# Input projection of a selective-scan block: three products of split operands in place of plain float32, from tile 5 on

### Which function is being tuned?

```python
# x: (128, 128, 512), t_emb: (128, 1024), d_inner = 1024, d_state = 16, all float32
xr, gate = split(x @ W_in.T, 2, axis=-1)          # W_in: (2048, 512)
xr = xr + t_emb[:, None, :]
xc = silu(causal_depthwise_conv4(xr, W_conv) + b_conv)
xn = layernorm(xc) * ln_g + ln_b
Bm, Cm, dt = split(xn @ W_xproj.T, 3, axis=-1)
dt = tanh(dt @ W_dt.T + b_dt) * 0.01
A = -tanh(A_log)
Ad = 1.0 + dt * A
Bd = Bm * minimum(norm(xn, axis=-1, keepdims=True), 1.0)
# per step: h = clip(h * ad + bd * xn_t, -10, 10);  y_t = c_t @ h
y = scan(...) + D * xn
out = x + (y * silu(gate)) @ W_out.T
```

### Which lines change?

From tile 5 on (chunks 4 to 7, slots of tiles 5 to 12) the products of the input projection are done as high*high + high*low + low*high in F32R. The weights' four quarters are split once, one a tile in tiles 1 to 4: ScalarE writes the high part into yt_hi and GpSimd the low part into yt_lo, and both are stored to an internal DRAM tensor `win_parts` (4 MB in all). The SBUF of `win` becomes a ring of two slots, each a quarter in both parts, loaded from `win_parts` slot by slot (2 x 2 x 512 KB a tile). Chunks 4 to 7 are loaded into xt[0] alone and split by ScalarE into chunk_hi (memory of xt[1]) and by GpSimd into chunk_lo (memory of xt[0]) (`in_place_of`). In ScalarE's order finish_rows stands ahead of high_part, in GpSimd's the residual's addition stands behind the second convolution in even tiles, and in SyncE's the gate's load stands ahead of the residual's.

```diff
@@ -36,6 +36,8 @@
 NPROJ = 3 * DS
 PAIRS = ITEMS // 2
 QUIET = TILES - TPC - 1
+SPLIT = 4
+FIRST_SPLIT_TILE = TPC * SPLIT - 3
 HROWS = P // 2
 QROWS = P // SETS_G
 
...
@@ -74,6 +76,12 @@
     return T // TPC + 1 + T % TPC, 2 - 2 * (T % TPC)
 
 
+def last_part(T, slot):
+
+    f, q = chunk_part(T - 1)
+    return f, q + slot
+
+
 BANK_ORDERS = bank_orders()
 
 
...
@@ -107,7 +121,7 @@
             return ctx.enter_context(nc.semaphore(name))
 
 
-        win = sb("win", [P, KI // 2, KD, CH])
+        win, ring = in_place_of("ring", "win", [P, KI // 2, KD, CH])
         wg_hi = sb("wg_hi", [P, KD, DI], F32R)
         wg_lo = sb("wg_lo", [P, KD, DI], F32R)
         wo_hi = sb("wo_hi", [P, KI, DM], F32R)
...
@@ -127,7 +141,12 @@
         expo = sb("expo", [P, 3])
         wdt = sb("wdt", [DS, DS])
 
-        xt = [sb(f"xt{b}", [P, KD, CH]) for b in range(2)]
+        xt, chunk_parts = [], []
+        for b, part in enumerate(("low", "high")):
+            raw, split = in_place_of(f"chunk_{part}", f"xt{b}", [P, KD, CH])
+            xt.append(raw)
+            chunk_parts.append(split)
+        chunk_lo, chunk_hi = chunk_parts
         xg_hi = sb("xg_hi", [P, KD, P], F32R)
         xg_lo = sb("xg_lo", [P, KD, P], F32R)
         tap0 = sb("tap0", [P, KI, SEQS, TS * TPC])
...
@@ -309,14 +334,34 @@
                 if f == 2:
                     sp.wait_ge(quarter_ready, 4)
                 elif f > 2:
-                    sp.wait_ge(*filled("xr", f - 2, 3))
-                sp.dma_start(xt[f % 2][:], xT[f]).then_inc(xt_loaded[f % 2], 16)
+                    sp.wait_ge(*filled("xr", f - 2 if f <= SPLIT else f - 1, 3))
+                b = f % 2 if f < SPLIT else 0
+                sp.dma_start(xt[b][:], xT[f]).then_inc(xt_loaded[b], 16)
+
+            def store_parts(q):
+                for part, (source, ready) in enumerate(((yt_hi, win_high), (yt_lo, win_low))):
+                    sp.wait_ge(ready, q + 1)
+                    sp.dma_start(win_parts[:, q, part].bitcast(F32), source[:].bitcast(F32).rearrange("p k x -> p (k x)")).then_inc(parts_stored, 16)
+
+            def load_ring(T, slot):
+
+                f, q = chunk_part(T)
+                q += slot
+                if T == FIRST_SPLIT_TILE:
+                    sp.wait_ge(*filled("xr", SPLIT - 1, 2 * slot + 1))
+                    sp.wait_ge(win_low, 2 * slot + 2)
+                    sp.wait_ge(parts_stored, 32 * (slot + 1))
+                else:
+                    sp.wait_ge(*filled("xr", *last_part(T, slot)))
+                for part in range(2):
+                    sp.dma_start(ring[:, 2 * slot + part].bitcast(F32).rearrange("p k x -> p (k x)"), win_parts[:, q, part].bitcast(F32))\
+                        .then_inc(ring_loaded[slot], 16)
 
             def load_gate(T):
                 if T < QUIET:
                     wait_above_zero(sp, yg_done, 2 * T)
                 else:
-                    sp.wait_ge(*filled("xr", 6, 3))
+                    sp.wait_ge(*filled("xr", CHUNKS - 1, 3))
                     if T >= QUIET + 2:
                         sp.wait_ge(xg_low, T - 1)
                 sp.dma_start(gate_x(T), xgate[T]).then_inc(gate_x_loaded(T)[0], 16)
...
@@ -398,16 +443,26 @@
                 low_parts(0, u)
             for T in range(TILES):
                 U, V = T + 1, T - 1
+                if 0 < T < QUIET:
+                    load_gate(T)
                 if V >= 0:
                     load_residual(V)
-                if 0 < T < QUIET:
-                    load_gate(T)
+                if T == 0:
+                    load_chunk(2)
                 if QUIET <= U < TILES:
                     load_gate(U)
-                if T % TPC == 0 and T // TPC + 2 < CHUNKS:
+                if FIRST_SPLIT_TILE <= U < QUIET:
+                    load_ring(U, 0)
+                if T > 0 and T % TPC == 0 and T // TPC + 2 < CHUNKS:
                     load_chunk(T // TPC + 2)
                 if U < TILES:
                     stack_first(U)
+                if 1 <= T <= KI // 2:
+                    store_parts(T - 1)
+                if U == FIRST_SPLIT_TILE:
+                    load_ring(U, 1)
+                if FIRST_SPLIT_TILE < U < QUIET:
+                    load_ring(U, 1)
                 if V >= 0:
                     store(V)
                 if U < TILES:
...
@@ -422,9 +477,19 @@
                 bank, _ = bank_use("xr", f, q)
                 if part == 0:
                     wait_above_zero(pe, *vacant("xr", f, q))
-                    if q in (0, 2):
+                    if q == 0 and f >= SPLIT:
+                        pe.wait_ge(chunk_low, f - SPLIT + 1)
+                    elif q in (0, 2) and f < SPLIT:
                         pe.wait_ge(xt_loaded[f % 2], 16 * (f // 2 + 1))
-                for kd in range(KD):
+                    if f >= SPLIT:
+                        pe.wait_ge(ring_loaded[q % 2], 32 * (2 * (f - SPLIT) + q // 2 + 1))
+                if f >= SPLIT:
+                    high, low = (ring[:, 2 * (q % 2) + i, :, part * P:(part + 1) * P] for i in range(2))
+                    for kd in range(KD):
+                        for w, x in ((high, chunk_hi), (high, chunk_lo), (low, chunk_hi)):
+                            mm = nc.tensor.matmul(wb[bank][:, part * CH:(part + 1) * CH], w[:, kd, :], x[:, kd, :],
+                                                  start=(kd == 0 and w is high and x is chunk_hi), stop=(kd == KD - 1 and w is low))
+                for kd in range(KD if f < SPLIT else 0):
                     mm = nc.tensor.matmul(wb[bank][:, part * CH:(part + 1) * CH], win[:, q, kd, part * P:(part + 1) * P],
                                           xt[f % 2][:, kd, :], start=(kd == 0), stop=(kd == KD - 1))
                 if part == 1:
...
@@ -819,6 +884,8 @@
 
             def copy_yg(h, V):
                 act.wait_ge(yg_turned, 2 * V + h + 1)
+                if 1 <= V <= KI // 2 and h == 0:
+                    act.wait_ge(parts_stored, 32 * V)
                 src = py[:, h * HALF:(h + 1) * HALF].rearrange("p (k x) -> p k x", k=4)
                 nc.scalar.activation(yt_hi[:, 4 * h:4 * h + 4, :], src, ACT.Copy).then_inc(yt_high, 1)
 
...
@@ -842,6 +909,15 @@
                                              ACT.Copy).then_inc(cf_copied, 1)
                 act.wait_ge(cf_copied, 2 * PAR * (U + 1))
                 act.sem_inc(bank_free[bank], 1)
+
+            def high_win(q):
+                act.wait_ge(*filled("ou", q))
+                wait_above_zero(act, parts_stored, 32 * q)
+                nc.scalar.activation(yt_hi[:].rearrange("p k x -> p (k x)"), win[:, q].rearrange("p k x -> p (k x)"), ACT.Copy).then_inc(win_high, 1)
+
+            def high_chunk(f):
+                act.wait_ge(xt_loaded[0], 16 * (f - SPLIT + 3))
+                nc.scalar.activation(chunk_hi[:], xt[0][:], ACT.Copy).then_inc(chunk_high, 1)
 
             def high_wo(i):
                 act.wait_ge(wo_loaded[i], 16)
...
@@ -906,13 +982,17 @@
                     silu_tile(T + 2)
                 scale_taps(q, f)
                 high_gate_x(T)
+                square(U)
                 scale_last(q + 1, f)
-                square(U)
+                finish_rows(U)
                 high_part(U)
-                finish_rows(U)
                 scale_taps(q + 1, f)
+                if T % 2 == 0 and SPLIT <= T // 2 + 2 < CHUNKS:
+                    high_chunk(T // 2 + 2)
                 copy_out(V)
                 silu_gate(0, T)
+                if T <= KI // 2:
+                    high_win(T - 1)
                 high_coefs(U)
                 copy_coefs(U)
                 if T % 2 == 0:
...
@@ -1031,6 +1111,15 @@
                 for h in halves:
                     cols = slice(h * HALF, (h + 1) * HALF)
                     nc.gpsimd.tensor_tensor(dx[V % 2][:, cols], dx[V % 2][:, cols], sg[:, cols], ALU.mult).then_inc(yg_done, 1)
+
+            def low_win(q):
+                pool.wait_ge(win_high, q + 1)
+                nc.gpsimd.tensor_tensor(yt_lo[:].rearrange("p k x -> p (k x)"), win[:, q].rearrange("p k x -> p (k x)"),
+                                        yt_hi[:].bitcast(F32).rearrange("p k x -> p (k x)"), ALU.subtract).then_inc(win_low, 1)
+
+            def low_chunk(f):
+                pool.wait_ge(chunk_high, f - SPLIT + 1)
+                nc.gpsimd.tensor_tensor(chunk_lo[:], xt[0][:], chunk_hi[:].bitcast(F32), ALU.subtract).then_inc(chunk_low, 1)
 
             def low_wo(i):
                 pool.wait_ge(wo_high, i + 1)
...
@@ -1109,8 +1198,17 @@
                 low_gate_x(T)
                 convolve(q, f)
                 low_part(U)
-                add_residual(V)
+                if T % 2 == 1:
+                    add_residual(V)
+                    if T <= KI // 2:
+                        low_win(T - 1)
                 convolve(q + 1, f)
+                if T % 2 == 0:
+                    if T <= KI // 2:
+                        low_win(T - 1)
```

(20 more changed lines are left out.)

### Where does the old version spend its time?

One profiled execution on the slowest core, in us unless ns is written; L12 is line 12 of the kernel. 1 busy time (PEld: TensorE's weight loads), 2 busy tenths in 40 slices (PEclk: granted clock), 3 DMA queues, 4 the chain that ended last, 5 costly groups with the idle time before them and its releaser, 6 DMA issues.

```text
span 632.4 us, 10689 instructions; the slowest of 8 cores (628.3 to 632.4 us)
## 1 busy us (share of the span) xinstructions
PE 600.5 (95%) x3520; PEld 370.2 (59%) x3520; DVE 473.8 (75%) x746; ACT 343.9 (54%) x831; POOL 407.7 (64%) x366
## 2 busy tenths in 40 slices
PE   3997899999999999999999999999999999999996
PEld 3885456656566665656555665656565665554544
DVE  0749786675767869787878878787868878999874
ACT  1247628357385665938485665838484755362301
POOL 5446755947658586777958586777858587646300
PEclk9867778888889999999999999999999999999999
DMA  8832211122121312112121312123121312222201
GB/s 219 293 100 72 96 52 51 50 85 82 43 77 53 107 60 82 60 69 96 66 83 53 116 53 80 60 72 96 63 80 55 113 42 77 66 84 77 81 13 50
DMA packets 32263, 50.99 MB, mean 81 GB/s; under 512 B 9408, under 2 KB 11072, under 8 KB 32208
## 3 DMA queue, kind: packets, MB, share of 16 engines
q1 hardware_dynamic: 32208, 50.31, 23.5%
HBM read 20.91 MB, written 4.19 MB: 40 GB/s over the span
## 4 chain that ended last, share of the span: by engine, by line
PE 74%; DVE 8%; ACT 6%; issue 6%; POOL 4%; DMA 1%; SPq 0%; DVEq 0%; ACTq 0%; POOLq 0%
PE py L525 16%; PE wb L428 13%; PE wb L565 13%; PE wb L478 10%; PE px L510 7%; DVE st L1227 5%; POOL dx L1033 3%; PE px L440 3%; PE wb L451 2%; PE py L539 2%; ACT cf L841 2%; ACT xn L763 2%; PE wb L459 1%; PE wb L497 1%; DMA wdt<-in_w_dt 1%
## 5 line engine op out<-in xcount | busy, mean ns | idle before, releaser
L1227 DVE CUSTOM_DVE_ANT_0 st<-px,st,lim 128x1024 f32<-128x1024 f32 x254 | 329.4, 1338 | 82.7 <-PE px L510 82.1
L525 PE MATMUL py<-st,lhc 128*32 128x512 f32 x1024 | 127.8, 618 | 2.8 <-issue 2.2
L428 PE MATMUL wb<-xt,win 128*128 128x256 f32 x416 | 106.5, 407 | 1.6 <-DVE q L1140 0.9
L969 POOL TENSOR_TENSOR tap<-tap,later 128x512 f32<-128x512 f32 x78 | 94.5, 1212 | 4.1
L428 PEld LDWEIGHTS wb<-xt,win 128*128 128x128 f32 x416 | 79.8, 200 | 18.9 <-issue 5.7
L510 PE MATMUL px<-stack,cf 32*128 32x512 f32 x512 | 77.3, 506 | 6.6 <-DVE st L1227 4.6
L841 ACT ACTIVATE cf<-wb 64x512 fp32r<-64x512 f32 x64 | 37.9, 593 | 49.0 <-PE wb L497 47.8
L743 ACT ACTIVATE later<-wb,early_consts 128x256 f32<-128x256 f32 x156 | 64.2, 507 | 0.0
L510 PEld LDWEIGHTS px<-stack,cf 32*128 32x128 f32 x512 | 31.0, 186 | 55.8 <-issue 35.6
L525 PEld LDWEIGHTS py<-st,lhc 128*32 128x32 f32 x1024 | 27.5, 111 | 59.5 <-issue 58.5
L478 PE MATMUL wb<-wg_hi,xg_hi 128*128 128x512 f32 x128 | 57.5, 449 | 2.4 <-ACT xn L798 1.4
(11 more groups left out here) (143 smaller groups left out, 1009.6 us busy)
## 6 DMA issues: line engine op xcount, KB each, us to landing
stack<-xhi SPq DMA_DIRECT2D x256, 64.0 KB, 1.9
stack<-xn SPq DMA_DIRECT2D x256, 32.0 KB, 1.8
xt<-in_xT SPq DMA_DIRECT2D x8, 512.0 KB, 4.6
res<-in_xtok SPq DMA_DIRECT2D x16, 256.0 KB, 2.9
out<-res SPq DMA_DIRECT2D x16, 256.0 KB, 2.3
sg<-in_xgate SPq DMA_DIRECT2D x13, 256.0 KB, 2.9
win<-in_w_in SPq DMA_DIRECT2D x4, 512.0 KB, 9.3
st<-in_w_gate SPq DMA_DIRECT2D x4, 512.0 KB, 14.3
```

The lines of the kernel that those rows point to most:

```text
L428: mm = nc.tensor.matmul(wb[bank][:, part * CH:(part + 1) * CH], win[:, q, kd, part * P:(part + 1) * P], xt[f % 2][:, kd, :], start=(kd == ...
L525: mm = nc.tensor.matmul(py[sg_ * QROWS:(sg_ + 1) * QROWS, h * HALF:(h + 1) * HALF], lhc[T % 2][:, sg_, u, :], state(u, s, g)[:, h * HALF:( ...
L969: nc.gpsimd.tensor_tensor(acc, acc, later[q % 2][tap - 1][:, :, :, 0:n].rearrange("p k n x -> p (k n) x"), ALU.add)\
L1227: nc.vector._custom_dve(ADD_SAT, out=state(u, s, g), in0=px[g][:], in1=before, s0=lim[T % 2][:, 0, col:col + 1], s1=lim[T % 2][:, 1, col:c ...
```

### How long did it take before?

| | us |
|---|---|
| device time, median of 3 | 635.25 |
| the profiled execution | 634.19 |
| its span on the slowest core (cores 628.3 to 632.4) | 632.4 |
| TensorE busy in the span | 600.5 (95%) |
| VectorE busy | 473.8 (75%) |
| GpSimd busy | 407.7 (64%) |
| ScalarE busy | 343.9 (54%) |
| products of the input projection in the tiles (L428), 416 records | 106.5 |
| a chunk's load (512 KB) from issue to landing, median | 4.6 |
| ScalarE, copy of 128x1024 to the high part (L818), one | 1.06 |
| GpSimd, subtraction of 128x1024 (L1020), one | 2.40 |
| DMA moved | 50.99 MB, mean 81 GB/s |

### What did the forecast say?

TensorE was taken to bound tiles 5 to 12: 12 us saved, 3 lost in first halves, 1 off in each of three tiles and 1 for tiles 1 to 4, net 5 to 6 us faster, 629.5 us, range 623 to 637.

### Faster or slower?

New time over old: 0.9896, so faster.

Over its runs beside the kernel before, the change took 628.24 us (median of 9) against 634.57 (median of 10); the ratio is 0.9896, 95% interval 0.9883 to 0.9909. By the ratio that is 1.04% or 6.6 us faster (the two medians are 6.3 us apart). This ratio and all that follow are taken over fast runs alone: three of the 9 (626.74, 651.79 and 667.16 us) are marked slow, since one die showed a lower granted clock than the other and took over 1% longer. The profiled execution took 626.87 us, its slowest core 625.1 (before 632.4); the granted clock was the same in the two profiled executions (0.940 to 0.949 by core, before 0.943 to 0.947).

A forecast was written before the change was run, and what follows sets the result against it.

The forecast's parts named there:

- TensorE is what tiles 5 to 12 wait for: From about 180 to 540 us the kernel waits for TensorE, busy 69.34 us of a 70 us stretch.
- A product of 256 columns in F32R takes about 0.12 us, unless the weight load sets the pace: Input projection, tiles 5 to 12: three reduced-format products take about 0.36 us, replacing one plain float32 product of 0.46.
- the way to a slower kernel at 0.15 us a product: Weight load per 256 columns: three products cost 0.45 us, nothing saved, streams delay transfers and copies; about 638 us; slower 0.19.
- A half saves 0.37 us, 12 us over 32 halves: Half a weight quarter, four blocks, saves 0.37 us of TensorE; four halves a tile and eight tiles make 12 us.
- The first half of a tile brings nothing: First quarter's first half only fills the wait for GpSimd's gate product; 8 x 0.37 = 3 us are lost.
- The other halves count in full: The remaining halves of tiles 5 to 12 sit between TensorE's own pieces, so their 9 us reach the end.
- The chunk's load and its copy cost 1 us in three tiles, tiles 1 to 4 another 1 us: Later chunk load and ScalarE copy ahead of the gate's bank copy: 1 us each in three tiles; tiles 1 to 4, 1 us.
- The streams (the split weights, loaded anew for every tile) hold nothing up: 2 MB of streamed weights per tile, a 512 KB load taking 4.6 us, lie mostly in slack.
- 12 - 3 - 4 = 5 us: 12 us saved by all halves, 3 lost in first halves, 1 off in three tiles and 1 for tiles 1 to 4.

### Why was the prediction right?

The forecast was 629.5 us (623 to 637) and a faster kernel at 0.68; the kernel took 628.24, 1.04% less than before (ratio 0.9896, interval 0.9883 to 0.9909). **The cause is TensorE time on the chain: three F32R products of 256 columns take 0.35 us where one plain float32 product took 0.46, and three of a tile's four halves lie on the path that sets the end, 0.98 us in the tile's chain and 0.92 by the tiles' lengths.** With all blocks plain again and every added copy, stream and order kept, and GpSimd's subtraction kept out of VectorE's way, the kernel took 1.0007 times the time of before (0.9993 to 1.0021): the whole gain was gone. That the total came out so near is in part luck, since two of its terms were too large and had opposite signs. Point by point:

- *TensorE is what tiles 5 to 12 wait for.* Right. The eight tiles fell from 283.2 to 276.4 us on the slowest core, 6.8 us, and by 7.2 on the other seven.
- *A product of 256 columns in F32R takes about 0.12 us, unless the weight load sets the pace.* Right: one started every 0.117 us. The record of a weight load is 0.19 us long, but it overlaps the products and did not set the pace, so the way to a slower kernel at 0.15 us a product did not come about.
- *A half saves 0.37 us, 12 us over 32 halves.* This term was sized too large. A half went from 1.83 to 1.50 us (1.80 to 1.47 in the chain), so it saves 0.33, and 32 of them 10.6 us. The forecast's own prices, 0.46 and 0.36 us, give 0.40 for four products, not the 0.37 it used. Twelve products at 0.117 us would be 1.40, but the first of a half takes 0.22 us to the next one's start, which the estimate left out.
- *The first half of a tile brings nothing, since it only fills the time until GpSimd's gate product is ready.* Right. TensorE's wait for that product grew from 0.6 to 3.9 us in all. With this half alone put back to plain float32 the kernel took 0.9902 times the time of before (0.9882 to 0.9921), the change 0.9896, and tiles 5 to 12 were as long as in the change (275.9 to 276.0 us on six cores, 276.0 to 276.2 on seven of the change).
- *The other halves count in full.* Right in the mechanism, too large in size: 8 x 0.98 = 7.8 us against the 9 forecast, and the tiles fell by 6.8 to 7.2. With the second half alone put back the ratio was 1.0001, which is 6.5 us over the change. But VectorE's last small operation of a tile (the limits, 0.17 us) had then slipped into GpSimd's 2.4 us subtraction that the change adds in every second tile, and was held 2.2 us. With a wait that puts the subtraction behind the limits the ratio was 0.9940; the half cost 2.7 us by the ratios and 2.6 in the eight tiles, against 8 x 0.33 = 2.6.
- *The chunk's load and its copy cost 1 us in three tiles, tiles 1 to 4 another 1 us.* Too large, and this made up for the 9 us. ScalarE did wait for the chunk three times, 1.1 us in all, but the gate's products waited for ScalarE's copy 1.4 us, as before. Tiles 1 to 4 took 152.3 to 153.0 us by core, 152.0 to 152.8 before. With all products plain and the subtraction kept behind the limits, so with all the added work, the eight tiles took 0.3 us more than before, and tile 10 makes nearly all of it.
- *The streams (the split weights, loaded anew for every tile) hold nothing up.* The forecast counted them as slack. With 14.7 MB of them left out the ratio was 0.9898 (0.9883 to 0.9913): no cost is seen in the time, although they took the DMA share from 0.21 to 0.45 in the tiles. The trace does show one delay: on the slowest core ScalarE waited 2.2 us for the gate's rows in tile 5, and that tile is 0.33 us longer than on the seven other cores, and than on any core with the streams left out.

So the forecast came from 12 - 3 - 4 = 5 us, rounded to 5 to 6. What was measured (6.6 by the ratio, 6.8 in the eight tiles of the slowest core) stands beside 10.6 - 2.6 - 0.6 = 7.4, where 0.6 is what tiles 5 and 10 take over the other six; most of the rest is the 0.06 us a tile between the chain and the tiles' lengths. What was missed altogether is the added subtraction's place. The forecast priced GpSimd's 2.4 us only as time on an engine with slack. In fact in the change, in each of tiles 6, 8 and 10 and on all 8 cores, the last of VectorE's limit operations and the subtraction start within 0.02 us of each other, and VectorE gets through: it is in time by less than the 0.33 us of a half. With the first half plain one of 24 was held, with the second half plain 22 of 24.

Tile 10 is 0.25 us longer than its neighbours in the change, in the kernel without streams and in the two in which a wait keeps the subtraction off the limits, and not in the kernel before; so it is due neither to the streams nor to that hold. The chain shows the place. ScalarE, done with the coefficients' copies (L908), signals (L911) and goes on to the next tile's activations (L817, L820), in tile 8 and then in tile 10:

```profile
383.62 0.02 ACTq L911
383.64 0.06 issue
383.70 0.04 ACTq L817
```

```profile
452.56 0.02 ACTq L911
452.58 0.34 issue
452.92 0.04 ACTq L817
```

Where 0.06 us pass in tiles 6, 8 and 12, and in tile 10 of the kernel before, 0.34 pass here and in tile 10 of every kernel measured after it, with nothing that the profile shows ScalarE waiting for. Why ScalarE pauses at this one place is open.

### What carries over to other kernels?

Before pricing a cheaper matmul form, split its uses by what follows: here those that fill another engine's latency (one in four) gave nothing back, and those between TensorE's own pieces gave all. Time added to GpSimd isn't free because the engine is idle: look at which short VectorE operations fall inside it, since a 0.17 us operation that was held for 2.2 us at the head of a chain cost 0.8 to 1.3 us a time, and 2.1 to 3.0 where TensorE's clock fell behind it. When undoing one part costs more than its own time, look for a pair of operations whose order it has turned over; one wait that fixes their order tells the two costs apart.

### What did the runs show of the hardware?

A long GpSimd operation holds a short VectorE one until it ends. VectorE's tensor_scalar on 128x16 float32, SBUF to SBUF, took 0.16 to 0.17 us alone, and 1.98 or 2.26 us when GpSimd's 2.4 us tensor_tensor on 128x1024 had started 0.44 or 0.16 us before it; in both cases it ended as GpSimd did. (In tiles 1 to 4 it took 0.5 to 0.8 us in several kernels, and 2.0 once in the head of the kernel before too.) VectorE's state update, with one operand in PSUM, took its usual 1.3 us beside GpSimd's operations. Where both start within 0.03 us the trace doesn't tell who wins, though VectorE mostly did: in the change all 24 took 0.16 or 0.17 us, and with the first half plain 23 of 24, while one whose record starts 0.01 us before the subtraction's took 2.42. When the first of the two began during GpSimd's addition before that, it too was held to that addition's end, for 0.66 us in one case, and the second got through between the two GpSimd operations. With the order fixed by a wait the collision was gone on all 8 cores, and the kernel with the second half plain went from a ratio of 1.0001 to 0.9940.

The Trainium skill, "SBUF — State Buffer", section "Who interferes with whom", says that VectorE in a perf mode that uses two ports, tensor_scalar among the operations that can enter it, and GpSimd exclude each other for the whole instruction: "Whoever issues first gets the shared pair for the whole instruction". By that rule, these traces agree: the hold lasted until the subtraction's end, 2.2 of its 2.4 us, and with the wait, where both limit operations are through before the subtraction begins, they took 0.16 or 0.17 us.

Some of these holds had a second price, TensorE's clock. In the kernel with the first half plain, on one core, TensorE sat idle for 0.53 and 0.66 us within two microseconds, and the granted clock over the next 5.3 us was 0.68 of full, against 1.00 in the rows around it. Two groups there, as TensorE's timeline has them:

```profile
375.20 1.98 PE L529 MATMUL wb<-xct,late_consts 128*64 128x128 f32 x16
377.11 2.64 PE L489 MATMUL wb<-chunk_high,ring 128*128 128x256 f32 x8
```

One tile earlier the same groups took 1.09 and 1.99 us. In the kernel with the second half plain it happened on three of the 8 cores, behind the hold in tile 10, where ScalarE's pause and the hold left TensorE idle for 0.44 and 0.66 us. The stretch from 448 to 450 us on one of them (core 2; the third number from the end is the granted clock):

```profile
448.00:450.00 2.00, 2.00 (x15) 1.67 (x12) 2.00 (x2) 1.04 (x2) 2.00 (x2) 0.50 1.01 393
```

A granted clock of 0.50 is the lower of the two levels (1.2 of 2.4 GHz); a mean of 0.68 is a stretch that ran at it in part. The tile with the first half plain was 3.0 us longer than its neighbours, the three with the second half plain 2.1 us each, while the same kernel's holds at full clock cost 0.8 to 1.3 on its slowest core. In the change and in the kernel before the clock stayed at 1.00 on every core in tiles 5 to 12.
